# Reordering TensorE's work in a head pair: both projections between the third and fourth tile's transposes, V behind them, output between the first and second tile's

## The edit

On TensorE, project_qk of both q and k now follows the turn of the previous unit's tile 2, then the inverse sums' transpose, then the turn of tile 3, then project_v, then the scores of tile 2. The output projection moves between the turns of tile 0 and tile 1. On ScalarE the copy of raw q goes ahead of the copy of tile 3. On VectorE the copy of the inverse sums goes between the rotations of q and k, and the copy of V goes from behind minimum 3 to just behind the rotation of k, ahead of minimum 2. No operation is added or taken away, and no wait's text changes.

```diff
@@ ScalarE
                 exp_p(u, 0)
+                if u + 2 < UNITS:
+                    save_raw(0, u + 2)
                 if u:
                     save_pt(u - 1, 3)
-                if u + 2 < UNITS:
-                    save_raw(0, u + 2)
                 exp_p(u, 1)
@@ TensorE
                     turn(u - 1, 2)
                 if u + 2 < UNITS:
                     project_qk(0, u + 2)
-                if u:
-                    turn(u - 1, 3)
                 if u + 2 < UNITS:
                     project_qk(1, u + 2)
                 if u:
                     turn_inverse(u - 1)
+                    turn(u - 1, 3)
+                if u + TB < UNITS:
+                    project_v(u + TB)
                 scores(u, 2)
                 if u:
                     context(u - 1)
                 scores(u, 3)
                 turn(u, 0)
                 routing(u)
-                if u + TB < UNITS:
-                    project_v(u + TB)
-                turn(u, 1)
                 if u >= 5:
                     output(u - 5)
+                turn(u, 1)
@@ VectorE
                 if u:
                     invert(u - 1)
-                for which in range(2):
-                    if u + 1 < UNITS:
-                        rotate(which, u + 1)
+                if u + 1 < UNITS:
+                    rotate(0, u + 1)
                 if u:
                     save_inverse(u - 1)
+                if u + 1 < UNITS:
+                    rotate(1, u + 1)
+                if u + TB < UNITS:
+                    save_v(u + TB)
                 minimum(u, 2)
                 for which in range(2):
                     if u + 1 < UNITS:
                         high_part(which, u + 1)
                 minimum(u, 3)
-                if u + TB < UNITS:
-                    save_v(u + TB)
                 if u:
                     scale_context(u - 1)
```

## What the kernel has to compute

```python
xn = _rmsnorm(x, gamma1)                      # x: (8, 512, 128)
q = (xn @ q_w + q_b).reshape(b, s, H, HD).transpose(0, 2, 1, 3)   # H, HD = 16, 64
k = (xn @ k_w + k_b).reshape(b, s, H, HD).transpose(0, 2, 1, 3)
v = (xn @ v_w + v_b).reshape(b, s, H, HD).transpose(0, 2, 1, 3)
q = _rope(q, theta)
k = _rope(k, theta)
scores = jnp.einsum('bhqd,bhkd->bhqk', q, k) * scale
scores = jnp.where(causal, scores, -jnp.inf)
attn = jax.nn.softmax(scores, axis=-1)
ctx = jnp.einsum('bhqk,bhkd->bhqd', attn, v)
ctx = ctx.transpose(0, 2, 1, 3).reshape(b, s, H * HD)
attn_out = ctx @ o_w + o_b + xn
an = _rmsnorm(attn_out, gamma2)
# then the router's logits, top 3 of 31 experts, and the experts
```

## Baseline

| what | value |
|---|---|
| time before | 1565.84 us, median of 3 (1554.7 to 1566.84) |
| profiled execution | 1560.98 us, span of the records 1559.2 us |
| TensorE matmul busy | 1206.0 us, 77% of the span |
| VectorE busy | 1100.0 us, 71% |
| ScalarE busy | 848.2 us, 54% |
| GpSimd busy | 888.2 us, 57% |

### Profiler output for the unedited kernel

The page is one execution under the profiler, slowest core; times in us unless marked ns, Lnnn a source line. Parts: engine busy times, 40 slices in busy tenths (PEclk is TensorE's granted clock), DMA queues, the critical chain, the costliest instruction groups (busy, mean ns, idle before and its releaser), DMA issues.

```text
span 1559.2 us, 31448 instructions
## 1 busy us (share of the span) xinstructions
PE 1206.0 (77%) x10372; PEld 835.3 (54%) x10372; DVE 1100.0 (71%) x2962; ACT 848.2 (54%) x2096; POOL 888.2 (57%) x726
## 2 busy tenths in 40 slices
PE   5885989999921799999999999999998851288750
PEld 2343666666621456666666666666665541266650
DVE  7764777777767587788988888898988824044335
ACT  3443444454423477787877878787787721032220
POOL 0226877787522454454584765858575524377773
PEclk7676999999965799999999999999999975599885
DMA  9999950000100222222232322323222211387746
GB/s 335 409 409 408 327 63 2 2 2 3 42 1 0 54 70 74 71 72 72 67 94 67 86 77 70 89 71 88 76 78 69 69 35 51 78 240 210 204 125 224
DMA packets 144552, 178.65 MB, mean 115 GB/s; under 512 B 23664, under 2 KB 106640, under 8 KB 144272
## 3 DMA queue, kind: packets, MB, share of 16 engines
q1 hardware_dynamic: 128016, 153.50, 32.5%
q0 software_dynamic: 7168, 14.79, 2.7%
q10 hardware_dynamic: 9216, 8.43, 1.9%
HBM read 59.37 MB, written 87.91 MB: 94 GB/s over the span
## 4 chain that ended last, share of the span: by engine, by line
PE 25%; DVE 16%; issue 16%; POOL 15%; SPq 10%; DMA 10%; ACT 7%; DVEq 0%; ACTq 0%; POOLq 0%
PE bank L865 16%; SPq L417 7%; POOL y_rows L601 7%; DMA slab_k<-slab_k 3%; POOL x_rows L565 3%; PE pt_banks L865 3%; DMA inv_rows<-rinv_t 3%; PE pt_banks L1105 3%; SPq L429 2%; PE bank L934 2%; PE bank L991 1%; DVE q_hl L1525 1%; DMA mod_store<-inv_rows 1%; DMA x_rows<-t_rows,dest 1%; POOL k_hl L551 1%
## 5 line engine op out<-in xcount | busy, mean ns | idle before, releaser
L545 POOL TENSOR_TENSOR slab_k<-slab_q 128x512 f32<-128x512 f32 x128 | 184.9, 1457 | 250.4 <-DVE slab_q L1520 233.9
L748 ACT ACTIVATE slab_v<-pt_banks 128x256 f32<-128x256 f32 (+3 forms) x256 | 179.7, 702 | 123.7 <-PE pt_banks L1105 123.3
L743 ACT ACTIVATE slab_q<-slab_q,low 128x128 f32<-128x128 f32 (+2 forms) x384 | 219.3, 573 | 26.4 <-DVE low L1534 25.9
L1534 DVE CUSTOM_DVE_ANT_0 slab_q<-bank,const 128x128 f32<-128x128 f32 (+2 forms) x384 | 180.0, 504 | 34.2 <-PE bank L865 33.2
L1520 DVE TENSOR_TENSOR slab_q<-slab_k,rope 128x1024 f32<-128x1024 f32 x128 | 167.5, 1328 | 25.1 <-DMA slab_k<-slab_k 24.9
L1105 PE MATMUL pt_banks<-const,slab_q 128*128 128x128 f32 x1024 | 154.0, 283 | 25.2 <-ACT slab_v L748 25.0
L865 PE MATMUL bank<-k_hl,q_hl 64*128 64x256 f32 (+2 forms) x1152 | 152.3, 369 | 21.1 <-DVE low L1534 11.4
L601 POOL DMA_INDIRECT y_rows<-slab_v,slab_q x128 | 124.6, 974 | 56.7 <-issue 38.7
L865 PE MATMUL bank<-slab_v,mod_store 128*64 128x512 f32 (+3 forms) x1024 | 152.0, 439 | 5.8 <-issue 5.8
L1105 PEld LDWEIGHTS pt_banks<-const,slab_q 128*128 128x128 f32 x1024 | 108.6, 141 | 84.3 <-ACT slab_v L748 51.7
L509 POOL TENSOR_SCALAR work<-work,small 128x512 f32<-128x512 f32 x64 | 127.7, 1996 | 44.3 <-ACT work L665 40.9
(11 more groups left out here) (279 smaller groups left out, 2677.3 us busy)
## 6 DMA issues: line engine op xcount, KB each, us to landing
x_rows<-slab_x SPq DMA_DIRECT2D x5, 13000.0 KB, 80.4
slab_k<-slab_k SPq DMA_DIRECT2D x512, 64.0 KB
mod_store<-inv_rows SPq DMA_DIRECT2D x128, 128.0 KB
slab_q<-x_rows SPq DMA_DIRECT2D x128, 65.0 KB
w_in<-w_rows ACTq DMA_DIRECT2D x64, 128.5 KB
w_in<-w_rows SPq DMA_DIRECT2D x64, 128.5 KB
w_rows<-in_w SPq DMA_DIRECT2D x2, 2048.0 KB, 56.2
picks<-y_rows SPq DMA_DIRECT2D x4, 768.0 KB, 4.8
```

The costliest lines, as they stand in the source:

```text
L545: nc.gpsimd.tensor_tensor((q_rot, k_rot)[which][:, u % 2, :], part[:, 2 * which, :], part[:, 2 * which + 1, :], ALU.add).then_inc((q_ready ...
L743: nc.scalar.activation(pr, pr, ACT.Exp, bias=low[:, t, h:h + 1], scale=-1.0, accum_out=rsum[:, u % 2, t, h:h + 1]).then_inc(p_exp, 1)
L748: nc.scalar.activation(pt[:, :, 0:t + 1, t * P:(t + 1) * P], pt_banks[:, :, 0:(t + 1) * P].rearrange("p h (k q) -> p h k q", q=P), ACT.Cop ...
L1534: v.tensor_tensor_reduce(out=prob[t][:, h, :], in0=bank[3 + h][:, score_cols(t)], in1=mask_b[:, SEQ - n:SEQ], scale=1.0, scalar=3e38, op0= ...
```

## A guess before measuring

TensorE was taken as nearest to full, busy 75.8 of 80 us. 46 units give back 18 us, 14 lose 1.5 us each, 21 us: net about 3 us more, 1569 us, range 1545 to 1592.

## Timing with the edit

New time over old: 1.0141, so slower.

The changed kernel took 1589.13 us (median, 1585.14 to 1591.31) against 1566.34 us before: ratio 1.0141, 95% interval 1.010 to 1.0182. It is slower by 1.4%.

A forecast was written before the change was run, and what follows sets the result against it.

The forecast's parts named there:

- The loss in every fourth unit: VectorE's early copy of V waits for the context, delaying minimum 2 and scores 3: about 1.9 us of TensorE's time in 14 units.
- The gain elsewhere: In 46 attention-loop units two waits fall away, bringing most units to 10.7 us, 0.4 us less each, 18 us in all.
- the loop through the inverse sums' copy: On VectorE the copy stood behind both rotations, and DMAs behind it feed the following rotations; moved earlier, this loop closes earlier.
- The unit of 11.1 us: Attention-loop time from one first score to the next, with about 0.55 us TensorE idle and a floor of some 10.5 us.
- The strongest way to slower: Late q and k parts in 14 units plus VectorE's routing work: 11 + 9 us more, 1589 us; slower by over 1%: 0.35.
- VectorE's routing work: Part of the slower case: it eats half of the gain in the other units, some 9 us more.
- The output's place: Output ahead of turn 1 on TensorE takes slack from tile 1's copy and minimum 3, so not all idle time goes.

## Afterwards

### Why the prediction was right in its range and low in its middle

The forecast was 1569 us with a range of 1545 to 1592; 1589.13 us was measured. The mechanism of the loss was right. Two terms of the sum were mis-sized, both in the same direction: the loss in every fourth unit left out the clock, and most of the gain in the other units did not come. The range was wide enough for both.

**The loss in every fourth unit: right, and the main cause.** The forecast said that VectorE's copy of V, moved ahead of the row minima of tile 2, must in 14 of the loop's 64 units (a unit is one pair of heads) wait for the previous unit's context (the product of the probabilities and V), which TensorE starts only after the scores of tile 2, and that this holds the scores of tile 3. That is what the kernel shows: in such a unit VectorE idles 2.67 to 3.27 us ahead of the copy and TensorE 1.81 us ahead of the scores, where 1.9 us had been forecast. With V's copy put back behind the minima of tile 3 in every fourth unit alone, the kernel took 1560.6 us instead of 1589.1, 0.64% less than the kernel before. Nothing else of the change is needed to explain the slowdown.

**The size of that loss: the clock was left out.** The forecast took 1.5 us net for each of the 14 units, 21 us; against the kernel before they lost 32.0 us. TensorE's idle time in them rose by 21.7 us, from 9.4 to 31.1, as forecast. The rest is the clock, to which the forecast gave nothing: behind 7 of the 14 pauses TensorE ran at 1.2 GHz for a while, and its busy time in these units rose from 153.5 to 163.7 us. With the pauses taken away it was 153.2 us.

**The gain elsewhere: the step that failed.** The forecast said that two waits fall away, the one of tile 3's transposes for ScalarE and the loop through the inverse sums' copy, so that the other units come down to 10.7 us, 0.4 us less each, 18 us in all. The other 49 units gained 4.0 us together, 0.08 us each. The old waits did shrink by about as much as forecast: unit by unit, TensorE's matmuls in these 49 units waited some 21 us less for ScalarE's copies, the minima and the low part of k. But some 16 us of new waits took their place: 7 us for the copy of the transposed inverse sums, ahead of V's product; 3 us for VectorE's inverse, to which TensorE now comes before it is made; and 6 us ahead of the context, 4 of them where ScalarE's copy of raw q now goes ahead of the copy of tile 3 that the context needs. The unit of 11.1 us that the forecast started from was also a short one: the mean of these 49 was 11.45 us before, with TensorE busy for 10.58, and 11.37 us after. With the inverse sums' copy early and V's copy left late everywhere, the kernel took 1570.3 us with the moves on TensorE and ScalarE and 1559.1 without them: these moves by themselves cost some 10 us.

**What the earlier copy of the inverse sums is worth.** Put alone into the kernel before, it took away VectorE's wait for the swap DMAs (24.9 to 0.4 us) and gave 1559.1 us, a ratio of 0.991 (0.9874 to 0.9946). Only about 3 us of that are seen in the loop of its profiled execution, so where the rest comes from stays open. The whole change with its stall taken away, 1560.6 us, is no better than this one move.

**The strongest way to slower: right in time, by luck.** It named 1589 us, to the microsecond what was measured, by 11 us for the low parts of q and k coming late after the stall and 9 us for VectorE's routing work. TensorE's matmuls waited less for the low part of k than before (8.5 to 2.6 us), and not at all in the 14 units or the ones right behind them, so the first part did not happen; the clock, 10 us, took its place. What VectorE's routing work took was not measured by itself.

**The output's place: no cause of the slowdown.** The forecast counted it as lost slack. With the output projection put back behind the transposes of tile 1, the kernel took 1590.5 us.

### What to carry to other kernels

Before an operation is moved up in an engine's list, read all of its waits, those that bind in one turn of the loop out of four too, and ask where the releaser stands in its own list: here a buffer's turn-over made the copy wait for work on TensorE, and held up behind it the minima that TensorE needed next. A stall of about 2 us in every fourth turn outweighs a gain of a few tenths in the others, even had that come in full. A move that is good in most turns can be made in those alone; V's copy left late in the 14 units took away the loss and kept the rest. And moves made together are worth timing one by one: here a single one of them, the earlier copy of the inverse sums, did as well as all of them without the stall.

### What the runs showed of the hardware

A pause of 1.81 us between matmuls, in a loop that ran at a granted clock of 1.00 ahead of it, was followed in 7 of 14 cases by a stretch at a lower mean granted clock (0.67 to 0.83). With the output projection put back, the same pause was again followed by a lower clock in 7 of 14 cases. At the low level, 0.50, eight matmuls took 2.05 us that take 1.06 us at 1.00. So a wait on a nearly full TensorE can cost more than its own length; here it was about 10 us of longer busy time on top of some 25 us of pauses (14 times 1.81).

The length of the pause alone does not decide it. In unit 56 of the kernel before, TensorE stood still just as long, and the granted clock stayed at 1.00:

```profile
1172.02 0.97 PE L865 MATMUL bank<-k_hl,q_hl 64*128 64x512 f32 x6 [1.89 <-DVE low L1534]
```

Why the clock fell behind some of these pauses and not behind others was not tried.
